# A recurrent attention and FFN kernel: the output sum of six chunks moves from VectorE to TensorE and ScalarE

### What does this kernel compute?

```python
_, (vec_states, reads) = jax.lax.scan(step, (vec0, S0), xs)
m = _rmsnorm(reads, rms_m_w).reshape(b, s, D)
vread = _rmsnorm(vec_states, rms_v_w)
gate = jax.nn.sigmoid(og_in)
return (jnp.concatenate([m, vread], axis=-1) @ W_out + b_out) * gate
...
x = x + s * g      # s: the branch above, g: SiLU of the FFN
```

### Which lines change?

For chunks 0 to 5, `final_reads` waits for the scaled vector part and adds it to the reads' bank with four more products, identity times V2. ScalarE copies the bank to SM in a new `copy_sums`, right behind the copy of XQT (in the last chunk behind `reads_sqrt`). VectorE's `final_sum` is no longer called for these six. Chunks 6 and 7 keep it.

```diff
+            def copy_sums(ch):
+                c = num(ch)
+                act.wait_ge(s["fin_m"], c + 1)
+                act.wait_ge(out_st, 64 * c + 64)
+                a.activation(SM[:, :], sums_bank(c)[:, :], ACT.Copy).then_inc(s["sm"], 1)
...
                     copy_xqt(nxt)
+                    if has(c, -2):
+                        copy_sums(prv2)
                     if has(c, 2):
                         evac_gates(nxt2)
                         evac_rotations(nxt2)
...
                     vec_scale(prv2)
                     reads_sqrt(prv)
+                    copy_sums(prv2)
                     vec_square(prv)
...
                 elif m == 12:
                     reads_inv(prv)
-                elif m == 14 and has(c, -2):
-                    final_sum(prv2)
...
                 elif m == 11:
                     reads_inv(prv)
-                    final_sum(prv2)
...
                     ins = mm(sums_bank(c)[:, t * 128:(t + 1) * 128], OC[:, 0, t * 128:(t + 1) * 128], w_os[:, 0, :],
-                             start=False, stop=(t == NG - 1))
+                             start=False, stop=(c >= NC - 2 and t == NG - 1))
+                if c < NC - 2:
+                    pe.wait_ge(s["v2"], c + 1)
+                    for t in range(NG):
+                        ins = mm(sums_bank(c)[:, t * 128:(t + 1) * 128], ident[:, :], V2[:, t * 128:(t + 1) * 128],
+                                 start=False, stop=(t == NG - 1))
                 ins.then_inc(s["fin_m"], 1)
```

### Where does the old version spend its time?

One profiled execution on the slowest core, in us unless ns is written; L12 is line 12 of the kernel. 1 busy time (PEld: TensorE's weight loads), 2 busy tenths in 40 slices (PEclk: granted clock), 3 DMA queues, 4 the chain that ended last, 5 costly groups with the idle time before them and its releaser, 6 DMA issues.

```text
span 518.3 us, 6039 instructions
## 1 busy us (share of the span) xinstructions
PE 384.7 (74%) x1311; PEld 229.8 (44%) x1311; DVE 448.1 (86%) x1715; ACT 248.3 (48%) x494; POOL 362.3 (70%) x290
## 2 busy tenths in 40 slices
PE   6969549746894898779977888789879486485625
PEld 2333225225434463546464536364537173274514
DVE  4844948956699999999999999999999999999972
ACT  2354454366249454845585448654654224133321
POOL 2350144818986996699869976898699759923941
PEclk9997959966997599768977996689776655566565
DMA  4164409300841294129331942074408210301323
GB/s 130 41 90 43 102 5 194 76 6 1 182 103 26 55 198 96 27 47 203 89 60 30 203 124 42 20 166 108 83 15 183 58 20 1 101 2 20 75 67 82
DMA packets 152106, 41.14 MB, mean 79 GB/s; under 512 B 135235, under 2 KB 150019, under 8 KB 152070
## 3 DMA queue, kind: packets, MB, share of 16 engines
q1 hardware_dynamic: 149326, 39.92, 36.7%
q10 hardware_dynamic: 2744, 0.85, 1.1%
HBM read 21.36 MB, written 18.09 MB: 76 GB/s over the span
## 4 chain that ended last, share of the span: by engine, by line
DVE 49%; PE 17%; POOL 13%; ACT 8%; issue 6%; DMA 3%; SPq 3%; DVEq 0%; ACTq 0%; POOLq 0%
DVE R L1245 7%; DVE MP L1354 6%; DVE S L1376 5%; DVE D_B L1359 5%; DVE D_B L1366 5%; DVE VP L1317 4%; POOL PQ L573 3%; PE PJ L1581 3%; DVE D_B L1324 3%; DVE S L1384 3%; PE PJ L1593 3%; DVE D_B L1178 2%; PE GATE_B L1619 2%; DMA LB<-ZR 2%; DVE HID L1205 2%
## 5 line engine op out<-in xcount | busy, mean ns | idle before, releaser
L1581 PE MATMUL PJ<-XC,w_tap 128*128 128x512 f32 x192 | 93.0, 631 | 4.2 <-ACT XC L840 3.8
L573 POOL TENSOR_TENSOR PQ<-S,Q 128x2048 f32<-128x2048 f32 (+4 forms) x25 | 73.4, 2965 | 3.5 <-DVE S L1384 3.4
L1581 PEld LDWEIGHTS PJ<-XC,w_tap 128*128 128x128 f32 x192 | 38.2, 202 | 50.2 <-issue 43.7
L1376 DVE SCALAR_TENSOR_TENSOR S<-S,GA,D_B 128x64 f32<-128x64 f32 x256 | 59.2, 273 | 0.0
L1317 DVE TENSOR_TENSOR VP<-LB,D_B 128x48 f32<-128x48 f32 x256 | 57.9, 226 | 0.0
L1354 DVE TENSOR_TENSOR MP<-S,K_B 128x256 f32<-128x256 f32 x128 | 53.6, 419 | 4.1
L1366 DVE TENSOR_TENSOR D_B<-K_B,DT 128x256 f32<-128x256 f32 x128 | 54.2, 423 | 1.4
L1359 DVE TENSOR_REDUCE D_B<-MP 128x32 f32<-128x256 f32 x128 | 53.5, 418 | 0.0
L1324 DVE TENSOR_REDUCE D_B<-VP 128x16 f32<-128x48 f32 x256 | 51.8, 202 | 0.0
L1593 PE MATMUL PJ<-YA,w_rot 128*128 128x512 f32 x32 | 25.9, 954 | 29.5 <-ACT RET L896 27.9
L527 POOL TENSOR_TENSOR HID<-HID,h_s 128x1408 f32<-128x1408 f32 x8 | 20.7, 2589 | 38.2 <-DVE h_s L1184 38.2
(11 more groups left out here) (228 smaller groups left out, 943.7 us busy)
## 6 DMA issues: line engine op xcount, KB each, us to landing
z_scratch<-ZR SPq DMA_DIRECT2D x7, 768.0 KB, 4.7
LB<-z_scratch SPq DMA_DIRECT2D x7, 768.0 KB, 6.3
OC<-reads_scratch SPq DMA_DIRECT2D x16, 256.0 KB, 3.3
qk_scratch<-ZQ SPq DMA_DIRECT2D x7, 512.0 KB, 3.8
LB<-qk_scratch SPq DMA_DIRECT2D x7, 512.0 KB, 4.5
v_scratch<-ZV SPq DMA_DIRECT2D x8, 256.0 KB, 3.5
LB<-v_scratch SPq DMA_DIRECT2D x8, 256.0 KB, 3.6
reads_scratch<-VH SPq DMA_DIRECT2D x8, 256.0 KB, 3.4
```

Source lines behind the costliest of these rows:

```text
L573: g.tensor_tensor(PQ[x][:, m0:m1, :, 0:HD].rearrange("q m (h j) i -> q (m h) j i", j=HD), S[:, slot:slot + n].rearrange("q m h j i -> q (m ...
L1376: ins = v.scalar_tensor_tensor(S[:, new, hl].rearrange("q j i -> q (j i)"), S[:, slot, hl].rearrange("q j i -> q (j i)"), GA[p][:, hl, m:m ...
L1581: ins = mm(o, w_tap[:, TAP_OF[u], j, :], XC[:, :, j:j + CT], start=(j == 0), stop=(j == TAPS - 1))
```

### How long did it take before?

| What | Value |
|---|---|
| Time, median of 3 (lowest to highest) | 519.16 us (517.52 to 522.5) |
| Profiled execution: time, span | 520.09 us, 518.3 us |
| TensorE busy | 384.7 us (74%) |
| VectorE busy | 448.1 us (86%) |
| ScalarE busy | 248.3 us (48%) |
| GpSimd busy | 362.3 us (70%) |
| VectorE's waits from 225 to 483 us | 2.0 us in all, 4 times |
| Granted TensorE clock, mean of the span | 0.768 |
| the same, 215 to 240 us | 0.62 |
| the same, 268 to 293 us | 0.80 |

### What happened to the run time?

The edit cost 1.1% of the run time.

The changed kernel took 526.62 us (median of 6, 523.25 to 528.13) against 521.62 us of the kernel before (median of 6, 517.52 to 522.91): a ratio of 1.011, with a 95% interval of 1.0076 to 1.0144. In a second set of runs it was 1.0105 (1.0066 to 1.0143). All ratios here come with the runs, are formed over the fast runs only (two of 17 runs of the kernel before, in the later set, took 524.24 and 1103.71 us and are left out of them), and are not exactly the quotient of the two medians.

What follows compares the result with a forecast made beforehand. The prediction took VectorE to bound the kernel where the change acts. It summed 5.2 us lost at boundaries and about 2 gained to 3 us slower, less where the clock is high: about 521.5 us, between 516 and 526.

Steps and rivals of the forecast that it cites:

- VectorE saves 0.5 us per chunk: Addition between delta and outer product: 0.69 us removed, a little latency hidden anyway, so about 0.5 us saved per chunk.
- TensorE needn't wait for the scaled vector part: Sum's products at a chunk's end: vector part ready at 219.55 us, before the reads' products end at 222.12.
- The chain grows by 2.7 us: Chain ending a chunk and opening the next: identity products add 2.08 us at low clock, ScalarE's bank copy 0.60.
- First and third boundary lose 2.6 us each: Into chunks 3 and 5: VectorE already waits 0.29 and 0.9 us, no slack, so some 2.6 us lost at each.
- The second boundary has 2.4 us of slack and full clock: Into chunk 4: SiLU ends 286.44, VectorE takes it 288.82; longer chain costs nothing, VectorE keeps 0.5 us.
- The fourth boundary looks like the second: Into chunk 6: expected like the passage into chunk 4, the longer chain costing nothing and VectorE keeping 0.5 us.
- The last two keep 0.5 to 0.6 us each: Last two of the six savings: no projections behind them, so VectorE keeps 0.5 to 0.6 us each.
- The rival: Full TensorE clock at first and third boundaries: products cost half, chain partly hides, VectorE keeps 3 us; 516.5 us, no chance given.
- the two tight boundaries: First and third boundaries, into chunks 3 and 5, where VectorE already waits and some 2.6 us each was expected lost.

### Why was the prediction right about the direction and too small?

The main cause of the measured 1.1% (526.62 us against 521.62): four identity products on TensorE and one bank copy on ScalarE were put into the chain that opens the next chunk, at two of the boundaries between chunks this chain also ran at a lower TensorE clock (mean 0.61 and 0.50 instead of 0.74 and 0.71), and VectorE waits for the end of it. Its waits for the gate's SiLU grew from 1.1 to 10.5 us, while the addition it lost was worth 0.5 us per chunk. The same products and the same copy, moved to where TensorE waited for ScalarE and ScalarE for TensorE, gave 518.73 us against 520.03 (ratio 0.9959, 0.9919 to 0.9999), with 0.8 us of such waits. The products alone in their place gave a ratio of 1.006 (1.0021 to 1.01), one more copy put into the kernel before, in the place of the copy, 1.003 (0.9998 to 1.0062), and the changed kernel with only its copy moved 1.0033 (0.9997 to 1.007).

The chain runs from VectorE's reciprocal for the vector part, near the end of a chunk, over the sum's products, the transposes, the copy to XQT, the gates, the rotations and the output gate to the next chunk's first SiLU. The kernel goes through its 256 steps in chunks 0 to 7; the first to fourth boundary are the passages into chunks 3, 4, 5 and 6. The forecast was 521.5 us, 516 to 526, slower by some 2.3 us than the 519.16 us known then. Point by point:

- **VectorE saves 0.5 us per chunk, not the addition's 0.69: right.** Chunk 2, which had no waits, took 52.12 us instead of 52.62. The addition's row is 0.69 us long, so some of it was hidden where it stood, between the delta and the outer product.
- **TensorE needn't wait for the scaled vector part where projections follow: right.** At the second boundary it was ready at 271.54 us, and the reads' products ended at 274.11. Where no projections follow, at the end of chunk 6, TensorE did wait for it once, 3.8 us, and VectorE's waits at the start of chunk 7 stayed at 0.4 us.
- **The chain grows by 2.7 us, the products at 2.08 and the copy at 0.6: right in kind, mis-sized.** The chain's own new work was less: 1.4, 1.35, 1.7 and 0.9 us of products at the four boundaries and 0.49 of copy. But the whole chain, from VectorE's reciprocal to the end of the SiLU, grew by 2.5, 4.4, 3.9 and 1.9 us.
- **First and third boundary lose 2.6 us each: right in size, the third by luck.** Chunks 3 and 5 took 2.49 and 2.64 us more. Into chunk 3 there was no slack and the chain grew by 2.5. Into chunk 5 it grew by 3.9 us, not 2.7, but it had 0.6 us of slack (the SiLU ended at 340.83 us and VectorE took it at 341.47), and the 0.9 us that VectorE had waited there for GpSimd went away.
- **The second boundary has 2.4 us of slack and full clock, so it costs nothing and 0.5 us is kept: wrong, and the step that failed.** Chunk 4 took 2.01 us more, with a wait of 2.44 us. The new work there, 1.35 + 0.49 = 1.8 us, would have fit into the slack. But unchanged work ahead of and behind it ran at the lower clock for longer: the bias and reads' products took 3.87 us instead of 2.19, the rotations 3.71 instead of 2.76, 2.6 us together. The mean granted clock in the chain was 0.61 instead of 0.74. A second trace of the changed kernel gave a wait of 2.46 us. The prediction took the clock of the kernel before as if it belonged to the place; with the change in, it was another, in both traces.
- **The fourth boundary looks like the second, and keeps its saving: right in part.** There the reads' products ran at the full clock before and after (1.16 us). It kept 0.17 of the 0.5 us; the chain grew by 1.9 us and VectorE waited 0.31 us.
- **The last two keep 0.5 to 0.6 us each: wrong for the last chunk.** From the start of chunk 7 to VectorE's reduction of the early reads it was 52.72 us before and after. The wait for GpSimd there grew from 1.31 to 1.90 us and took the saving:

```profile
495.44 2.10 DVE L1245 TENSOR_REDUCE R<-PQ 128x208 f32<-128x1872 f32 x1 [1.31 <-POOL PQ L580]
...
498.40 2.10 DVE L1254 TENSOR_REDUCE R<-PQ 128x208 f32<-128x1872 f32 x1 [1.90 <-POOL PQ L580]
```

  (The first row is of the kernel before, the second of the changed one.) In the kernel with the addition cut to 8 columns it was 1.89 us.

In the walk from chunk 1 to chunk 7 chunks 3, 4 and 5 lost 7.1 us together and chunks 2 and 6 kept 0.7, which gives the 6.5 us that it grew. Predicted were 5.2 us lost and about 2 gained. The medians differ by 5.0 us and the ratio stands for 5.7. The range missed by 0.6 us in absolute time; that the median of before also rose from 519.16 (3 runs) to 521.62 (6 runs) is part of it.

The rival, a full clock at the two tight boundaries and 516.5 us, didn't come: the mean clocks were 0.60 and 0.50. The parts don't add up: in the walk, the products alone cost 4.9 us, the copy alone 0.6, and the addition cut gave 1.2, 4.3 together where the change has 6.5. With only the copy moved the walk was 4.9 us shorter than the changed kernel's, for 0.6 us of work per boundary, and its first three chains ran at 0.72, 0.71 and 0.85 instead of 0.60, 0.61 and 0.50. So the runs show that the place of the added work is the cause; how the loss divides between products, copy and clock they don't show. The clock in the chain differs from one arrangement to the other, and in the changed kernel it came out the same in two traces. Which idle stretch decides it wasn't isolated and stays open. In the changed kernel the granted clock fell from the full level, 2.4 GHz, to 1.2 GHz between 264 and 266 us, in which TensorE worked for only 0.2 us. The Trainium skill, TensorE: Matmul & The Clock Gate, section What's actually happening, has the gate set its ratio "based on how busy the PE has been recently"; with that the trace agrees. The window, in the columns that the last section explains:

```profile
264.00:266.00 2.00, 0.20 (x2) 0.00 (x0) 1.93 (x10) 1.97 (x8) 2.00 (x1) 0.65 0.00 0
```

### What carries over to other kernels?

Taking work off the busiest engine pays only what its next wait leaves; first find the chain that ends at that wait, and don't put the work there. The engine that takes it over may have an idle place a few instructions further on, and here this moved the ratio from 1.011 to 0.9959 (0.9919 to 0.9999) with the same instructions. A slack read in the kernel before holds only at the clock it was read with, so a boundary with 2.4 us of slack and a chain partly at full clock is not a safe one.

### What did the runs show of the hardware?

- The granted clock at a place changes with the arrangement of the instructions. Two traces of the changed kernel gave chains of 22.52, 21.69, 22.94 and 22.53, 21.70, 22.96 us, while one copy of 0.6 us moved by a few instructions changed the third from 22.94 to 16.68 us, at a mean clock of 0.85 instead of 0.50. The window around the longer of the two, in the changed kernel (us, then busy time of TensorE, its weight loads, VectorE, ScalarE and GpSimd, the granted clock, DMA share, GB/s):

```profile
320.00:345.00 25.00, 20.27 (x56) 13.00 (x57) 21.55 (x98) 13.84 (x22) 21.07 (x15) 0.50 0.18 43
```

  It isn't fixed by the arrangement alone. Ten executions of the changed kernel with only its copy moved took 518.8 to 521.22 us where the mean granted clock of the span was 0.790 to 0.796 (five) and 522.16 to 524.44 us where it was 0.782 to 0.787 (five). In the kernel with the products alone four at 0.787 to 0.795 took 518.73 to 522.01 us and six at 0.779 to 0.783 took 524.32 to 526.27.

- Four float32 identity products of 128x128 took 1.06 us at the full clock (at 382.91 us in the changed kernel) and up to 2.08 at the lower one (at 433.49), like the reads' products (1.16 and 2.08); as an adder of two tiles they are dearer than VectorE's single 0.69 us.
- A table load of ScalarE took 1.28 us and stands in the chain behind XQT at each of the four boundaries. The copy of the sum ended at 276.97 us, the load at 278.27, and the next function started at 278.28:

```profile
276.99 1.28 ACT L895 ACT_TABLE_LOAD   x1
```

  The Trainium skill, ScalarE: Activation LUTs, section What ACT_TABLE_LOAD costs, has about 1283 ns for the load, as here, and about 1380 ns more of drain for a switch; between the copy's end and the next function's start this trace has 1.31 us in all, room for the load alone, and the measurement decides.
